# First attention with the keys' product folded into the queries' weights, and idle products in three stretches of a two-layer transformer kernel

## The chip, the cores and the metric

The kernel runs on one core of one Trainium2 chip, as one program. The metric is the device time of one execution in microseconds (us), lower is better. Every time here is of the same inputs.

## What is computed

Two layers over x of 8 sequences x 512 tokens x 128 features, all in 32-bit floats. The functions that matter here (the feed-forward parts are a top-1 mixture of 16 experts of 128 x 512 x 128, and one of 4 experts):

```python
def _L0_attn_ref(x, Wq, bq, Wk, bk, Wv, bv, Wo, bo):   # x is layer-normalised
    Q = x @ Wq.T + bq
    K = x @ Wk.T + bk
    V = x @ Wv.T + bv
    scores = jnp.einsum('bqd,bkd->bqk', Q, K) / jnp.sqrt(d)
    scores = scores * _gaussian_mask(x.shape[1], x.dtype)   # one factor per key
    attn = jax.nn.softmax(scores, axis=-1)
    return jnp.einsum('bqk,bkd->bqd', attn, V) @ Wo.T + bo

x = x + _L0_attn_ref(_layernorm(x, axis=-1), ...)
x = x + _L0_ffn_ref(_layernorm(x, axis=-1), ...)     # 16 experts, capacity 256 tokens
x = x + _L1_attn_ref(_layernorm(x, axis=-1), ...)    # one head of 128
x = x + _L1_ffn_ref(_layernorm(x, axis=-1), ...)     # attention of 16 heads of 8, then 4 experts, chosen by floor(key) mod 4
```

Layer normalisation here has no learned scale or shift, so the 128 features of a normalised token sum to zero.

## The kernel before, in words

Six stages follow each other. Each of the five engines has its own program, written out by hand (TensorE is PE, VectorE is DVE, ScalarE is ACT, GpSimd is POOL, SyncE is SP and issues most DMAs). An engine runs its instructions in the written order; semaphores join the engines. The order of the code is the order of the work: there is no scheduler.

1. First attention (0 to about 132 us): `one_head_pe`, `one_head_act`, `one_head_dve`, `one_head_pool`, called with `gated=True`. The loop is over 8 batches `it` of 512 tokens, cut in T=4 tiles of 128. Ahead of it `keep_busy(bank[6], 3 * D, 4)` (L1871) lets PE multiply the identity with weights while the first tokens are normalised; nothing reads its result. Per batch: PE transposes the normalised tokens (L321), ACT copies them to `xnT` (L482), PE makes the queries (L328) and the keys (L334), ACT copies the queries to `qT` with their bias (L486), and DVE makes `kT` from the keys' PSUM bank: plus `bk`, times the Gaussian mask, which carries the factor 1/sqrt(128) (`k_copy`, L618). Then come scores (L373), the row maximum on DVE (L623), exp on ACT (L500), transposes of the probabilities (L383), their copy (L507), and the mix with the values (L396). From `it` = 2 on each batch also carries the gate of the first experts for the batch two before it: logits on PE (L296), a chain of small DVE operations (`logits`, `choice`, L552 to L569), and the ranks on PE (L305 to L310), which wait for the one-hot tile `oh` of that chain. In DVE's order `k_copy` of the next batch stands behind `choice`, and in PE's the next batch's scores stand behind the ranks.
2. The first experts (about 148 to 208 us): `first_pe` and its like. An indirect DMA of POOL per tile (L775) sorts the tokens.
3. Second attention (about 222 to 320 us): the same functions, `gated=False`. Here the keys' product is folded already (`wqk`, L718), since this attention has neither bias nor mask.
4. The heads (320 to 676 us): `heads_pe` and its like. 256 steps `u`, and a lead of LEAD=13 steps ahead of them (u from -13 to -1). `units(u)` says which units a step holds, and all engines walk the same list. An "S" unit is two score products of PE (L1054) into a pair of PSUM banks, and a row maximum over both by DVE (L1274, 256 of them); two pairs of banks go round, so PE can be two S units ahead of DVE. A "T" unit is the turned product (L1065), with exp on ACT (L1149). "xT" (L1098), "Q", "K" (L1102) and "V" (L1107) make the next batch's operands; V of the first batch stands in the lead, at u = 4 - LEAD. `halves(u)` and `mix` (L1079) add the weighted values up in bank 7 (`MIX`). At `key_step` ACT sums the router's products (`key_sums`, L1178), DVE chooses the expert (`choose`), and PE makes the ranks ("RK", L1015 to L1027); for the last batch this is at u = 244.
5. The last results and their router (676 to about 691 us), in `second_pe`: `results(0)`, `results(1)` (L1581), `turned_results` (L1588), `turn(0)` (L1550), `outputs` (L1594), then the loop over units.
6. The second experts (to the end): 19 units of 256 tokens. Per unit PE does `hidden(u)` (L1558), `turn(u + 1)` (L1550) and `outer(u - 1)` (L1571); ACT does `relu(u)` (L1627) and then `rows_copy(u + 1)` (L1617), which `hidden(u + 1)` needs. Behind `outer(0)` PE makes the last ranks, which wait for DVE's `choose`.

```python
        def keep_busy(to, width, times):
            for _ in range(times):
                nc.tensor.matmul(to[:, 0:width], W("ident"), w_all[:, 0:width], start=True, stop=True)
```

Of the kernel before, what the change touches and what calls it, by code (L numbers as in the profile page):

```python
# [53 lines left out]
for name, width in (("ident", D), ("q0", D), ("k0", D), ("bq0", 1),  # L54
                    ("v0", D), ("o0", D), ("g0", E0), ("q1", D), ("k1", D), ("v1", D), ("qh", D), ("kh", D), ("vh", D),
                    ("oh", D), ("gauss", S), ("bk0", 1), ("bv0", 1), ("bvh", 1)):
    WCOL[name] = (at, at + width)
    at += width
WTOT = at
WFIRST = WCOL["bq0"][1]  # L60
# [15 lines left out]
def build(nc, x_in, w_in, r_in, c_in, pack0_in, pack1_in, out):  # L76
# [5 lines left out]
    with ctx:  # L82
# [201 lines left out]
        def one_head_pe(pe, s, layer, out_product):  # L284
# [39 lines left out]
            def queries_keys(it, start):  # L324
                pe.wait_ge(s["xT"], it + 1)
                if not start:
                    pe.wait_ge(s["x_out"], it * T - T + 1)
                nc.tensor.matmul(bank[1][:, :], W("q0") if gated else wqk[:, :], xnT[:, :], start=True, stop=True  # L328
                                 ).then_inc(s["q_ps"], 1)
                if not gated:  # L330
                    return
                if not start:
                    pe.wait_ge(s["x_out"], it * T - T + 2)
                nc.tensor.matmul(bank[2][:, :], W("k0"), xnT[:, :], start=True, stop=True).then_inc(s["k_ps"], 1)  # L334
# [96 lines left out]

            transposes(0, True)
# [32 lines left out]
        def one_head_act(act, s, bq, bv):  # L465
# [64 lines left out]

            x_copy(0, True)
# [12 lines left out]
        def one_head_dve(v, s, bk, mask):  # L544
# [71 lines left out]
            def k_copy(it):  # L616
                v.wait_ge(s["k_ps"], it + 1)
                nc.vector.scalar_tensor_tensor(out=kT[:, :], in0=bank[2][:, :], scalar=bk, in1=mask,  # L618
# [79 lines left out]
            if gated:  # L698
                nc.vector.memset(ohs[:, 0, :], 0.0).then_inc(GL["ohs"], 1)
            if gated:  # L700
# [253 lines left out]
        def units(u):  # L954

            if u < 0:
                at = [("S", (u + LEAD) // 8, (u + LEAD) % 8)]
                if u == 4 - LEAD:
                    at.append(("V", 0, 0))
# [71 lines left out]
        def heads_pe(pe):  # L1031
# [98 lines left out]
            for u in range(-LEAD, END):  # L1130
                for unit in units(u):
                    do(unit)
                for m, half in halves(u):
                    mix(m, half)
# [409 lines left out]
        def second_pe(pe, s):  # L1544
# [53 lines left out]
            pe.wait_ge(M["s_free"], len(S_NO))  # L1598
            results(0)
            results(1)  # L1600
            turned_results()
            turn(0)
            outputs()
            for u in range(U1 + 1):
                if u < U1:
                    hidden(u)
                if u + 1 < U1:
# [6 lines left out]
        def second_act(act, s):  # L1614
# [29 lines left out]
            rows_copy(0)  # L1644
            for u in range(U1 + 2):
                if u < U1:
                    relu(u)
                if u + 1 < U1:
# [172 lines left out]
        def _(act):  # L1821
# [3 lines left out]
            nc.scalar.copy(rinv[:, 0:1], W("bq0"))  # L1825
# [43 lines left out]
        def _(pe):  # L1869
            pe.wait_ge(first_weights, 16)  # L1870
            keep_busy(bank[6], 3 * D, 4)  # L1871
# [9 lines left out]
def lay_out(x):  # L1881
# [10 lines left out]
    put("q0", x["L0_attn_Wq"].T)  # L1892
    put("k0", x["L0_attn_Wk"].T)
# [79 lines left out]
```

## Time and profile before

| what | us |
|---|---|
| device time, median of 3 runs | 774.43 |
| the 3 runs | 771.9, 774.43, 778.91 |
| the profiled execution, its own time | 776.05 |
| its span, first to last instruction | 774.3 |
| PE busy / DVE busy / ACT busy | 704.8 / 574.9 / 487.3 |

The profiled execution's own time is 1.75 us above its span, for what lies around the first and the last instruction. The last 8 us of the span hold no work of PE, DVE or ACT. Mean granted TensorE clock over the span: 0.96 of full speed. The clock has two levels, 1.2 and 2.4 GHz, written 0.50 and 1.00.

### The profile page before, as it was taken

Reading aid. Unit: us, or ns where it says so; the run is one execution under the profiler, and the core shown is the slowest. Engines: PE = TensorE matmul, PEld = TensorE weight load, DVE = VectorE, ACT = ScalarE, POOL = GpSimd, SP = SyncE. Lnnn points to the kernel's source line nnn. Section 1 sums busy time; section 2 is a strip of 40 time slices with the busy share of each in tenths; the row PEclk is TensorE's granted clock in tenths of the full one; section 3 lists DMA queues with packets and bytes.
Section 4 is the critical chain, followed back from the end, with each engine's and each line's share of the span. In section 5 each row is a group of like instructions: output and inputs, shape, how many; then the busy total and the mean of one; then the engine's idle time right before and its main releaser. Section 6 shows DMA issues by size and latency. Waiting matters only on the chain.

```text
span 774.3 us, 15953 instructions
## 1 busy us (share of the span) xinstructions
PE 704.8 (91%) x5765; PEld 428.4 (55%) x5765; DVE 574.9 (74%) x1317; ACT 487.3 (63%) x1071; POOL 428.7 (55%) x502
## 2 busy tenths in 40 slices
PE   6999987899988999789999989999999989889991
PEld 3767666799846778523343424343343423379990
DVE  6578887233255764789989898989899899468762
ACT  2645544133124656359989888989789888846771
POOL 4366787600068865313183745868187845427874
PEclk9999999899999999869999999999899999999996
DMA  5899200187411001103040301313042321268850
GB/s 168 306 421 417 119 22 30 40 219 225 116 34 34 18 8 28 28 14 69 16 69 15 63 14 37 61 56 67 11 69 70 62 29 57 96 194 250 282 180 19
DMA packets 82158, 78.12 MB, mean 101 GB/s; under 512 B 54805, under 2 KB 72334, under 8 KB 79648
## 3 DMA queue, kind: packets, MB, share of 16 engines
q1 hardware_dynamic: 76992, 66.22, 30.0%
q0 software_dynamic: 4800, 9.82, 3.9%
q10 hardware_dynamic: 288, 1.06, 0.4%
q8 instruction: 46, 0.75, 0.4%
q14 instruction: 32, 0.26, 0.1%
HBM read 33.95 MB, written 31.68 MB: 85 GB/s over the span
## 4 chain that ended last, share of the span: by engine, by line
PE 52%; DVE 33%; issue 5%; POOL 4%; ACT 4%; DMA 1%; POOLq 0%; SPq 0%; DVEq 0%; ACTq 0%
DVE qrows L1274 26%; PE psum L373 6%; PE psum L1079 6%; PE psum L396 6%; PE psum L885 4%; PE psum L873 4%; PE psum L1065 3%; PE psum L383 3%; PE psum L1558 3%; PE psum L282 2%; ACT shared L1149 2%; PE psum L1571 2%; PE psum L1102 2%; PE psum L360 1%; PE psum L1107 1%
## 5 line engine op out<-in xcount | busy, mean ns | idle before, releaser
L1274 DVE TENSOR_REDUCE qrows<-psum 128x2 f16<-128x1024 f32 x256 | 296.1, 1223 | 15.8 <-PE psum L1054 14.5
L1149 ACT ACTIVATE shared<-psum 128x512 f32<-128x512 f32 x512 | 267.1, 602 | 46.9 <-PE psum L1065 44.4
L1079 PE MATMUL psum<-shared,vh 128*32 128x256 f32 x2048 | 164.5, 400 | 0.1
L1065 PE MATMUL psum<-qs,ks 32*128 32x512 f16 x512 | 143.4, 397 | 3.0 <-ACT shared L1149 3.0
L1054 PE MATMUL psum<-ks,qs 32*128 32x512 f16 x512 | 103.6, 405 | 12.3 <-DVE qrows L1274 11.4
L1065 PEld LDWEIGHTS psum<-qs,ks 32*128 32x128 f16 x512 | 41.8, 91 | 111.9 <-ACT shared L1149 70.7
L500 ACT ACTIVATE pr<-psum,nmax 128x512 f32<-128x512 f32 x64 | 44.1, 689 | 67.0 <-DVE nmax L623 65.5
L396 PEld LDWEIGHTS psum<-vv,pr 128*128 128x128 f32 x512 | 65.6, 192 | 21.2 <-issue 20.8
L1079 PEld LDWEIGHTS psum<-shared,vh 128*32 128x32 f32 x2048 | 42.8, 109 | 55.6 <-issue 40.4
L785 POOL DMA_INDIRECT x_rows<-expert_rows,slot_all x32 | 33.0, 1033 | 70.0 <-DMA expert_rows<-yo 61.4
L396 PE MATMUL psum<-vv,pr 128*128 128x128 f32 x512 | 67.7, 276 | 0.0
L1378 POOL TENSOR_TENSOR qT<-qT,r_all 128x512 f32<-128x512 f32 x7 | 8.9, 1267 | 98.6 <-ACT qT L1155 98.6
L623 DVE TENSOR_REDUCE nmax<-psum 128x1 f32<-128x512 f32 x64 | 43.3, 686 | 21.1 <-PE psum L373 20.9
L507 ACT COPY pr<-psum 128x512 f32<-128x512 f32 x64 | 37.7, 589 | 20.2 <-PE psum L383 20.0
L1780 POOL DMA_INDIRECT out<-yo,ids x38 | 39.1, 1030 | 13.0 <-issue 8.5
L1054 PEld LDWEIGHTS psum<-ks,qs 32*128 32x128 f16 x512 | 24.3, 91 | 37.5 <-DVE qrows L1274 23.8
L383 PE MATMUL psum<-w_all,pr 128*128 128x128 f32 x256 | 39.0, 275 | 3.4 <-ACT pr L500 3.4
L635 DVE SCALAR_TENSOR_TENSOR x_rows<-psum,rinv,x_rows 128x128 f32<-128x128 f32 x64 | 22.2, 350 | 26.2 <-PE psum L396 24.7
L1440 POOL DMA_INDIRECT slots<-x_rows,slot_all x28 | 27.7, 990 | 23.7 <-DVE slot_all L1216 16.0
L775 POOL DMA_INDIRECT slots<-x_rows,slot_all x32 | 31.8, 992 | 10.6 <-issue 8.6
L383 PEld LDWEIGHTS psum<-w_all,pr 128*128 128x128 f32 x256 | 30.5, 143 | 12.8 <-issue 8.2
L926 DVE TENSOR_SCALAR pr<-psum,shared 128x256 f32<-128x256 f32 x32 | 14.0, 479 | 30.1 <-PE psum L873 30.1
(276 smaller groups left out, 1326.4 us busy)
## 6 DMA issues: line engine op xcount, KB each, us to landing
slots<-rg SPq DMA_DIRECT2D x17, 1040.0 KB, 26.8
shared<-experts SPq DMA_DIRECT2D x30, 578.0 KB, 4.7
rg<-slots SPq DMA_DIRECT2D x19, 260.0 KB, 4.0
vh<-experts SPq DMA_DIRECT2D x5, 578.0 KB, 4.2
x_rows<-x SPq DMA_DIRECT2D x8, 256.0 KB, 2.8
slots<-rg SPq DMA_DIRECT2D x2, 1024.0 KB, 6.2
rg<-slots SPq DMA_DIRECT2D x16, 128.0 KB, 2.5
expert_rows<-yo SPq DMA_DIRECT2D x16, 128.0 KB, 4.2
```

Of the source, the lines that this page charges most:

```text
L373: nc.tensor.matmul(bank[4 + t % 2][:, :], qT[:, t * P:(t + 1) * P], kT[:, :] if gated else xnT[:, :], start=True, stop=True).then_inc(s["s ...
L383: ins = nc.tensor.transpose(bank[6 + t % 2][:, c * P:(c + 1) * P], pr[:, t % 2, c * P:(c + 1) * P], W("ident"))
L396: ins = nc.tensor.matmul(bank[Z_BANK[t]][:, 0:D], prT[:, t % 2, c * P:(c + 1) * P], vv[:, c, :], start=(c == 0), stop=(c == T - 1))
L500: nc.scalar.activation(pr[:, t % 2, :], bank[4 + t % 2][:, :], ACT.Exp, bias=nmax[:, t:t + 1], accum_out=rsum[:, t:t + 1]).then_inc(s["p"], 1)
L507: nc.scalar.copy(prT[:, t % 2, :], bank[6 + t % 2][:, :]).then_inc(s["pt"], 1)
L623: nc.vector.tensor_reduce(nmax[:, t:t + 1], bank[4 + t % 2][:, :], AX, ALU.max, negate=True).then_inc(s["nmax"], 1)
L1054: ins = nc.tensor.matmul(bank[first + a], qs1[rows, par, g, t, :], ks[rows, par, g, :, :], start=True, stop=True)
L1065: nc.tensor.matmul(x, ks[rows, n // G % 2, n % G, c, :], qs2[rows, n % 2, :], start=True, stop=True).then_inc(s["t_full"], 1)
L1079: ins = nc.tensor.matmul(MIX[32 * j:32 * j + 32, part], vh[:, n // G % 2, at:at + 32], ptm[:, m % 4, j, part], start=(n % 2 == 0 and c == ...
L1149: ins = nc.scalar.activation(ptm[:, m % 4, k % 4, :], x, ACT.Exp, scale=SCALE_H)
L1274: return nc.vector.tensor_reduce(qrows[:, n // G % 2, n % G, t, 32 * j + 24:32 * j + 57:32], pair, AX, ALU.max, negate=True)
L1780: nc.gpsimd.indirect_dma_start(out=out, out_offset=bass.IndirectOffsetOnAxis(ap=ids[:, u % NI, t:t + 1], axis=0), in_=yo[:, u % NX, t, :], ...
```

## The change

- The queries' and the keys' weights come in untransposed. In the start, DVE adds to each row of the keys' weights a constant, so that the row sums to `bk` (the old sum is taken off, 1/128 of the difference goes to each column). PE multiplies the queries' weights with that, and makes one more column for `bq`; ACT copies both over the queries' weights and bias. A query is then the old query times the keys' weights. The normalised token has features that sum to zero, so adding 1 to each of them (the 1.0 in the new `k_copy`) brings in `bk`.
- So the keys' product (L334) goes in all 8 batches, and `k_copy` reads `xnT` in place of the PSUM bank: it waits for `xT` in place of `k_ps`, and both its inputs are in SBUF.
- `bk0` moves into the first piece of the weights' DMA (386 columns for 385).
- The idle products in the start are 12 of 128 columns in place of 4 of 384.
- The heads' lead: V goes from u = 4 - LEAD to u = 1 - LEAD; one idle product of 256 columns stands behind each S unit from u = -11 to -2.
- At u = 244 PE waits for the last S unit's maximum and makes three idle products of 256 columns, ahead of the mix.
- In the results: idle products of 256 columns (one ahead of `results(0)`, two behind `results(1)`) and two of 128 columns behind `turn(0)`; `turn(1)` goes ahead of `hidden(0)` on PE, and `rows_copy(1)` ahead of `relu(0)` on ACT.

```diff
@@ queries_keys
+                if gated and start:
+                    pe.wait_ge(A["fold"], 3)
                 nc.tensor.matmul(bank[1][:, :], W("q0") if gated else wqk[:, :], xnT[:, :], start=True, stop=True
                                  ).then_inc(s["q_ps"], 1)
-                if not gated:
-                    return
-                if not start:
-                    pe.wait_ge(s["x_out"], it * T - T + 2)
-                nc.tensor.matmul(bank[2][:, :], W("k0"), xnT[:, :], start=True, stop=True).then_inc(s["k_ps"], 1)
@@ one_head_pe, ahead of transposes(0, True)
+            if gated:
+                pe.wait_ge(A["fold"], 1)
+                nc.tensor.matmul(bank[1][:, 0:D], W("q0"), W("k0"), start=True, stop=True)
+                nc.tensor.matmul(bank[1][:, D:D + 1], W("k0"), W("bq0"), start=True, stop=True).then_inc(A["fold"], 1)
@@ one_head_act, ahead of x_copy(0, True)
+            if gated:
+                act.wait_ge(A["fold"], 2)
+                nc.scalar.copy(w_all[:, WCOL["q0"][0]:WCOL["bq0"][1]], bank[1][:, 0:D + 1]).then_inc(A["fold"], 1)
@@ one_head_dve
             def k_copy(it):
-                v.wait_ge(s["k_ps"], it + 1)
-                nc.vector.scalar_tensor_tensor(out=kT[:, :], in0=bank[2][:, :], scalar=bk, in1=mask,
+                v.wait_ge(s["xT"], it + 1)
+                nc.vector.scalar_tensor_tensor(out=kT[:, :], in0=xnT[:, :], scalar=1.0, in1=mask,
                                                op0=ALU.add, op1=ALU.mult).then_inc(s["k"], 1)
...
                 nc.vector.memset(ohs[:, 0, :], 0.0).then_inc(GL["ohs"], 1)
+                v.wait_ge(first_weights, 16)
+                rest = nmax[:, 0:1]
+                then(nc.vector.tensor_reduce(rest, W("k0"), AX, ALU.add))
+                then(nc.vector.scalar_tensor_tensor(out=rest, in0=rest, scalar=-1.0, in1=bk, op0=ALU.mult, op1=ALU.add))
+                nc.vector.scalar_tensor_tensor(out=W("k0"), in0=rest.broadcast_to([P, D]), scalar=1.0 / D, in1=W("k0"),
+                                               op0=ALU.mult, op1=ALU.add).then_inc(A["fold"], 1)
@@ units
-                if u == 4 - LEAD:
+                if u == 1 - LEAD:
                     at.append(("V", 0, 0))
@@ heads_pe
                 for unit in units(u):
                     do(unit)
+                if 1 - LEAD < u < -1:
+                    keep_busy(MIX, PAIR, 1)
+                if u == STEPS - 32 + key_step(B - 1):
+                    pe.wait_ge(s["s_free"], S_NO["S", B * G - 1, 7] + 1)
+                    keep_busy(bank[1], PAIR, 3)
                 for m, half in halves(u):
                     mix(m, half)
@@ second_pe
+            keep_busy(bank[3], PAIR, 1)
             results(0)
             results(1)
+            keep_busy(bank[3], PAIR, 2)
             turned_results()
             turn(0)
+            keep_busy(bank[3], P, 2)
             outputs()
+            turn(1)
             for u in range(U1 + 1):
                 if u < U1:
                     hidden(u)
-                if u + 1 < U1:
+                if 1 <= u < U1 - 1:
                     turn(u + 1)
@@ second_act
             rows_copy(0)
+            rows_copy(1)
             for u in range(U1 + 2):
                 if u < U1:
                     relu(u)
-                if u + 1 < U1:
+                if 1 <= u < U1 - 1:
                     rows_copy(u + 1)
@@ the start of PE
-            keep_busy(bank[6], 3 * D, 4)
+            keep_busy(bank[6], D, 12)
@@ lay_out
-    put("q0", x["L0_attn_Wq"].T)
-    put("k0", x["L0_attn_Wk"].T)
+    put("q0", x["L0_attn_Wq"])
+    put("k0", x["L0_attn_Wk"])
```

PE's order in the start of the kernel, before: idle products (L282), transposes, queries (L328), keys (L334), four small products, the first scores (L373).

```order
L282 MATMUL psum<-w_all 128x384 x4
L321 MATMUL psum<-w_all,xn 128x128 x4
L328 MATMUL psum<-xnT,w_all 128x512
L334 MATMUL psum<-xnT,w_all 128x512
L436 MATMUL psum<-w_all 128x128
```

And of the change (line numbers have moved; L431 and L432 are the fold, L330 the queries):

```order
L282 MATMUL psum<-w_all 128x128 x12
L431 MATMUL psum<-w_all 128x128
L432 MATMUL psum<-w_all 128x1
L321 MATMUL psum<-w_all,xn 128x128 x4
L330 MATMUL psum<-xnT,w_all 128x512
L437 MATMUL psum<-w_all 128x128
```

Two products have come ahead of the transposes, and one of 512 columns has gone behind the queries.

PE's order in the heads' lead, before: the S units' products (L1054), and V (L1107) behind the fifth unit.

```order
L1054 MATMUL psum<-ks,qs 128x512 x10
L1107 MATMUL psum<-w_all,atT 128x128 x4
L1054 MATMUL psum<-ks,qs 128x512 x16
L1065 MATMUL psum<-qs,ks 128x512
L1054 MATMUL psum<-ks,qs 128x512 x2
```

And of the change (L1064 are the S units, L1117 is V, L282 the idle products):

```order
L1064 MATMUL psum<-ks,qs 128x512 x4
L1117 MATMUL psum<-w_all,atT 128x128 x4
L1064 MATMUL psum<-ks,qs 128x512 x2
L282 MATMUL psum<-w_all 128x256
L1064 MATMUL psum<-ks,qs 128x512 x2
L282 MATMUL psum<-w_all 128x256
```

V now stands behind the second S unit, where PE had nothing to do but wait for DVE, and idle products fill the waits from the third unit on.

PE's order from the results to the first unit's second half, before (L1581, L1588 and L1594 are the results, L1550 a unit's transposes, L1558 its hidden layer):

```order
L1581 MATMUL psum<-w_all,otm 128x128 x8
L1588 MATMUL psum<-w_all,ath 128x128 x4
L1550 MATMUL psum<-w_all,rg 128x128 x2
L1594 MATMUL psum<-w_all,atT 128x128 x4
L1558 MATMUL psum<-exT,vh 128x256 x4
L1550 MATMUL psum<-w_all,rg 128x128 x2
L1558 MATMUL psum<-exT,shared 128x256 x4
```

And of the change:

```order
L282 MATMUL psum<-w_all 128x256
L1596 MATMUL psum<-w_all,otm 128x128 x8
L282 MATMUL psum<-w_all 128x256 x2
L1603 MATMUL psum<-w_all,ath 128x128 x4
L1565 MATMUL psum<-w_all,rg 128x128 x2
L282 MATMUL psum<-w_all 128x128 x2
L1609 MATMUL psum<-w_all,atT 128x128 x4
L1565 MATMUL psum<-w_all,rg 128x128 x2
L1573 MATMUL psum<-exT,vh 128x256 x4
L1573 MATMUL psum<-exT,shared 128x256 x4
```

The second unit's transposes have moved ahead of the first unit's hidden layer, so the two hidden layers stand back to back.

## Rows read from the trace of the kernel before

**Rows 1.** The page, granted clock in 40 slices of the span, tenths of full speed.

```profile
PEclk9999999899999999869999999999899999999996
```

**Rows 2.** The page, the chain that ended last, by line.

```profile
DVE qrows L1274 26%; PE psum L373 6%; PE psum L1079 6%; PE psum L396 6%; PE psum L885 4%; PE psum L873 4%; PE psum L1065 3%; PE psum L383 3%; PE psum L1558 3%; PE psum L282 2%; ACT shared L1149 2%; PE psum L1571 2%; PE psum L1102 2%; PE psum L360 1%; PE psum L1107 1%
```

**Rows 3.** The chain in order of time, second batch: start us, us, what.

```profile
24.83 0.86 PE psum L334 x2
25.69 0.89 PE psum L396 x8
```

**Rows 4.** Timeline, first attention, PE and DVE: start, us, engine, line, [idle before].

```profile
97.03 1.05 PE L396 MATMUL psum<-vv,pr 128*128 128x128 f32 x8
98.59 0.20 PE L305 MATMUL psum<-oh,c_all 128*128 128x64 f16 x1 [0.51 <-DVE oh L567]
98.65 0.75 DVE L618 SCALAR_TENSOR_TENSOR kT<-psum,w_all 128x512 f32<-128x512 f32 x1
99.50 0.67 PE L373 MATMUL psum<-kT,qT 128*128 128x512 f32 x1 [0.60 <-issue]
```

**Rows 5.** L563 (ns min/median/max, x8), then DVE beside POOL on the timeline.

```profile
L563 DVE TENSOR_TENSOR wide<-lg,r_lmax x8: 218/1078/1306, 50.4 to 136.4; 128x64 f32<-128x64 f32 x8
...
94.58 1.01 POOL L256 TENSOR_TENSOR rstd<-var,neg_half 128x4 f32<-128x4 f32 x1
95.54 0.23 DVE L556 TENSOR_TENSOR wide<-lg,r_lmax 128x64 f32<-128x64 f32 x1
98.10 1.06 POOL L775 DMA_INDIRECT slots<-x_rows,slot_all  x1 [0.16 <-issue]
98.31 0.23 DVE L567 TENSOR_TENSOR oh<-r_all,r_best 128x64 f16<-128x64 f32 x1
```

**Rows 6.** Timeline of the start, PE and DVE.

```profile
4.13 5.30 PE L282 MATMUL psum<-w_all 128*128 128x384 f32 x8 [4.13 <-DMA w_all<-weights]
9.27 0.60 PE L321 MATMUL psum<-w_all,xn 128*128 128x128 f32 x4
10.54 1.13 PE L328 MATMUL psum<-xnT,w_all 128*128 128x512 f32 x2 [0.68 <-ACT xnT L482]
13.46 0.29 DVE L715 TENSOR_TENSOR r_all<-psum,r_all 128x128 f32<-128x128 f32 x1
```

**Rows 7.** Heads' lead, PE and DVE; then a stretch: PE busy, clock, DMA share, GB/s.

```profile
327.34 14.97 DVE L1274 TENSOR_REDUCE qrows<-psum 128x2 f16<-128x1024 f32 x13 [0.99 <-PE psum L1054]
343.50 1.23 DVE L1274 TENSOR_REDUCE qrows<-psum 128x2 f16<-128x1024 f32 x1 [1.18 <-PE psum L1054]
...
325.00:343.00 18.00, 13.64 (x68) 0.50 0.07 15
```

**Rows 8.** The last key sums, PE and ACT.

```profile
661.89 1.07 PE L1079 MATMUL psum<-shared,vh 128*32 128x256 f32 x16
662.90 0.39 PE L1065 MATMUL psum<-qs,ks 32*128 32x512 f16 x2
663.98 4.07 ACT L1149 ACTIVATE shared<-psum 128x512 f32<-128x512 f32 x8
```

**Rows 9.** The results and the first units, PE and DVE.

```profile
680.82 1.45 PE L1594 MATMUL psum<-w_all,atT 128*128 128x128 f32 x8 [0.46 <-ACT atT L1643]
682.07 3.32 PE L1558 MATMUL psum<-exT,vh 128*128 128x256 f32 x8
686.58 2.00 PE L1558 MATMUL psum<-exT,shared 128*128 128x256 f32 x8 [0.97 <-ACT exT L1617]
...
689.78 0.17 DVE L1204 TENSOR_TENSOR oh<-r_all,r_ef 128x16 f16<-128x16 f32 x1
```

**Rows 10.** Two of PE's waits, at 16.39 and at 457.44, and the clock behind.

```profile
18.07 0.66 PE L383 MATMUL psum<-w_all,pr 128*128 128x128 f32 x4 [1.67 <-ACT pr L500]
...
459.24 0.19 PE L1015 MATMUL psum<-oh,c_all 128*128 128x32 f16 x1 [1.80 <-DVE qrows L1274]
461.00:463.00 2.00, 2.00 (x20) 0.50 0.00 0
```

More of the change, by code:

```diff
@@ L53 @@
 at = 0
-for name, width in (("ident", D), ("q0", D), ("k0", D), ("bq0", 1),
+for name, width in (("ident", D), ("k0", D), ("q0", D), ("bq0", 1), ("bk0", 1),
                     ("v0", D), ("o0", D), ("g0", E0), ("q1", D), ("k1", D), ("v1", D), ("qh", D), ("kh", D), ("vh", D),
-                    ("oh", D), ("gauss", S), ("bk0", 1), ("bv0", 1), ("bvh", 1)):
+                    ("oh", D), ("gauss", S), ("bv0", 1), ("bvh", 1)):
     WCOL[name] = (at, at + width)
@@ L59 @@
 WTOT = at
-WFIRST = WCOL["bq0"][1]
+WFIRST = WCOL["bk0"][1]
 RCOL = {}
@@ L1824, in _ @@
             act.wait_ge(first_weights, 16)
-            nc.scalar.copy(rinv[:, 0:1], W("bq0"))
+            nc.scalar.copy(rinv[:, 0:1], W("ident")[:, 0:1])
             one_head_act(act, A, W("bq0"), W("bv0"))
```

## The prediction

> **What bounds the kernel now.** I read the chain that ended last first [rows 2]: it runs through PE and DVE, with DVE's row maxima of the heads (L1274) alone a quarter of the span. So no engine bounds the whole; each stage has its own limit, and an edit is worth what the last wait of its own stage gives back. Then the clock's line on the page [rows 1]: nearly full speed, with dips. Then the chain and the timeline at each place that the change touches. In the first attention the chain is PE's in the first batches, and from the third on it goes through DVE's gate operations and the ranks. In the heads it is DVE's. In the results and the second experts it is PE's again. A measurement of this kernel tells about 1% (7.7 us) from no change, since the three runs shown lie 7 us apart.
>
> **The change part by part.** The sum is made against the profiled execution, 776.05 us by its own time, which lies 1.6 us above the median shown (774.43).
>
> *The keys' product, second and third batch.* The chain passes straight through L334, 0.86 us, and goes on with a mix on the same engine [rows 3]. Without it the mix and the scores come 0.86 us earlier, since DVE's new `k_copy` then needs only `xnT`, which ACT wrote before the queries began. What is late next is the copy of the queries, which ends just before the mix does. Two batches: -1.7 us.
>
> *The keys' product, later batches.* Here DVE ends the wait. The mix on PE starts at 97.03, PE then idles until the ranks at 98.59, waiting 0.51 for `oh`; DVE makes `kT` from 98.65 for 0.75, and the scores begin at 99.50, right behind it [rows 4]. The product that goes stands ahead of the mix, so PE's wait grows by 0.86 and nothing else moves. In five such batches the 4.3 us of PE work that vanish are worth nothing. `k_copy` itself may be a little quicker, with its addend a constant; I take 0 to -0.06 each, and 0.2 in all. So most of what the title promises is hidden anyway.
>
> *A rule against this.* `k_copy` now has two SBUF inputs. L563, such an operation on 64 columns, takes 218 ns at least, yet 1078 in the median: five of its eight stood behind a wide POOL operation. But L556 ran in 0.23 under POOL's L256, and L567 in 0.23 under an indirect DMA's issue [rows 5]; these are what POOL does where `k_copy` stands from the fourth batch on. I therefore take no cost, and keep 0.86 us per batch (L563's median less its minimum) as the other end. The Trainium skill, SBUF — State Buffer, section "SBUF: two separate sides", says that DVE with two SBUF inputs and a GpSimd operation that reads SBUF hold one port pair in turn, whichever starts first for its whole length. The rows of L563 agree, and L556's short one shows that it does not bite on every POOL operation.
>
> *The start.* PE's idle products take 5.30 us at half clock, the transposes follow at 9.27, the queries at 10.54, and DVE's first copy behind the four small products at 13.46 [rows 6]. The new idle products have the same columns. Added are the fold (two products, about 0.4 us in front of the transposes, since one of 128 columns takes two passes of 0.11 by rows 3), and ACT's copy of 129 columns ahead of `x_copy`. I put the queries 0.6 late. Then L334's 0.86 goes from in front of the four small products, and `k_copy` no longer stands in front of DVE's first copy. Net -0.2, between -0.8 (the fold hidden) and +1.0 (narrow products that load their weights more often run slower at half clock, and the clock rises later). DVE's three added operations start with the weights at 4.1 and, at some 0.25 each like L556 [rows 5], hold the tokens' statistics up by 0.1 or so; the normalisation is hidden behind the idle products, which run until 9.27 anyway.
>
> *The heads' lead.* DVE is the bound and stood idle 0.99 us before 327.34, because V ran at half clock between two S units, and 1.18 us before 343.50, where the transposes of the second batch did [rows 7]. All of 325 to 343 ran at half clock [rows 7]. V moves into PE's wait behind the second S unit: -1.0. DVE needs 14.97/13 = 1.15 us per S unit; PE's S unit and an idle product (two passes of 256 columns, 0.43 by the rate of rows 3) fit in at full clock. If the clock stays up, the transposes and Q cost DVE about 0.2 and 0.1 less than they leave now, so I take 0.9 of the 1.18. At half clock the idle product takes 0.86 and still roughly fits, as PE is two units ahead. Sum -1.9, between -0.5 and -2.2.
>
> *The last key sums.* The mix at 661.89 is followed by T units at 662.90, and ACT takes the first of them at 663.98 [rows 8]. Three idle products cost 3 x 0.43 = 1.3 us between the T units and that mix, and DVE's maximum is no wait. The next T then starts at 664.2, and ACT, which needs it some 0.3 after its start, is 0.5 late. From there on PE and ACT are both full, so it stays. The clock did not fall here in this trace, so nothing comes back: +0.5, between 0 and +1.3.
>
> *The results.* `outputs` took 1.45 us, partly at half clock, `hidden(0)` 3.32 for what `hidden(1)` does in 2.00, and `hidden(1)` waited 0.97 for ACT's copy of its rows [rows 9]. The added products lie in PE's waits for ACT and DVE. With the clock up and `turn(1)` ahead, `hidden(0)` starts at 682.0, and two hidden layers of 1.75 (2.00 with the last one's way out of the array), two transposes of 0.1 and `outer(0)`, 1.8 as a sum of 16 passes of 0.11, end near 687.5, where they now end at 688.6 + 2.0 = 690.6. But the ranks behind it wait for `oh`, which ends at 689.95 [rows 9] through a chain of DVE and POOL that starts at `outputs` and so gains only its half-clock share, 0.4. So PE goes on at 689.85 in place of 690.8: -1.0, and two of the three microseconds won turn into a new wait. Between -1.4 and +0.5 (the new `turn(1)` waits for its rows, and ACT with it).
>
> *The clock in the new waits.* Ahead of 459.24 PE waited 1.80 us, with only the light ranks behind, and the clock fell [rows 10]; the dip in the 29th of the 40 slices (542 to 561 us) lies at a later batch's key sums [rows 1]. Ahead of 18.07 it waited 1.67 between full products and nothing fell [rows 10]. The new waits are of that size: 0.51 + 0.86 = 1.4 and then the light ranks and 0.60 in five batches [rows 4], and about 2.1 before the last ranks. A fall costs about 3.32 - 2.00 = 1.3 us where PE is the bound [rows 9]. No row has such a wait between full products with light ranks inside. So 0 falls and 6 falls are the ends, 0 to +7.9; the nearest row on full products (18.07) had none, the nearest with ranks had one. I take one: +1.3.
>
> Sum: -1.7 - 0.2 - 0.2 - 1.9 + 0.5 - 1.0 + 1.3 = -3.2 us. 776.05 - 3.2 = 772.85; against the median, 774.43 - 3.2 = 771.2. That is the forecast.
>
> **The rivals.**
> - *No fall in the new waits.* For it: the wait of 1.67 at 18.07. Against: the key sums. The sum is -4.5: 769.9.
> - *The clock falls in all or nearly all of the new waits* (the slower side). The place is PE between the mix and the scores of batches four to eight, and before the last ranks; the price is 1.3 each. From four falls on it eats the gain of 4.5, and with six the kernel is 3.4 slower: 777.8. For it: the key sums of rows 10, and of the dip in rows 1. Against: there many of the products around were light.
> - *The port.* Each `k_copy` of batches two to eight waits for a wide POOL operation: the two gains of 0.86 go, and five batches lose 0.86. -3.2 + 1.7 + 0.2 + 4.3 = +3.0: 777.4. For it: L563. Against: what POOL does at 98.10.
> - *The lead does not do what it is written for*: its products are too thin for the clock, only V's move counts: 774.43 - 2.3 = 772.1.
> - *The fold is exposed in the start*, and the idle products at the key sums cost all of 1.3: +1.2 + 0.8: 773.2.
>
> The Trainium skill, TensorE: Matmul & The Clock Gate, part 4, says that transposes do not count as PE being busy for the clock. By it the results of before, mostly transposes, had little that counts, and the added plain products are worth more than their time; that would make the clock in the results safer and leave the sum as it is, and no row here separates transposes from products.
>
> **How the numbers follow.** The forecast has 0.44, no fall 0.20, falls throughout 0.12, the port 0.05, the lead 0.10, the exposed start 0.09. Only the case of no falls, with the best end of lead and start on top, reaches 7.7 us; with the spread of the runs I give faster by over 1% 0.12. Slower by over 1% needs the falls or the port and a bad median: 0.06. Within 1%: 0.82. The range goes from 766.5 (no fall, and the good ends: 4.5 + 0.6 + 0.3 + 0.5 + 0.4, less 1.6 for a low median) to 777.5 (falls throughout or the port).
>
> **What would show it.** Right: in the second and third batch the scores start 0.86 us earlier after the queries; from the fourth on the period per batch stays as it is, with PE idle 1.4 before the ranks; `k_copy` takes 0.69 to 0.75; no idle time of DVE around 326, and 1.00 as the clock from 323 to 343; T units half a microsecond late behind the key sums; `outer(0)` followed by a wait of 2 us for `oh`. Wrong: `k_copy` over 1 us (port); dips of the clock between 50 and 125 us or at 690 (falls); a `k_copy` that PE waits for in the second batch; heads that still start at half clock.

## The result, and the profile after

The changed kernel takes 777.76 us (median of 20 runs, 771.39 to 782.50) against 774.53 us (20 runs, 771.48 to 781.10): ratio 1.0035, 95% interval [1.0019, 1.0052]. It is slower by 0.35%. The forecast was 3.2 us faster; the kernel is some 3 us slower. The profiled execution took 775.81 us by its own time and spans 774.0 us, so it is one of the changed kernel's quicker ones, and its trace shows less loss than the median has.

The page of the changed kernel, granted clock and busy time:

```profile
PE 705.8 (91%) x5805; PEld 433.1 (56%) x5805; DVE 575.0 (74%) x1320; ACT 488.2 (63%) x1072; POOL 429.1 (55%) x502
...
PEclk9999998899999999859999999999999999999996
```

Against [rows 1] the 17th and 18th slices (310 to 348 us) read 85 where they read 86, so the clock still falls in the heads' lead, which the new idle products were to prevent. The granted clock is 0.50 from 324.4 to 344.9 us here, and was from 323.1 to 343.6 before. The dip of before in the 29th slice is absent in this execution, though no product of the change stands there: in the trace of before the clock fell behind key sums at 459.7, 545.0 and 633.8 us, in this one at none of them. From the 19th row maximum of the heads to the last, the changed kernel's execution took 315.4 us and the other 318.0. So the two spans (774.0 and 774.3) are nearly equal only because this execution won 2.6 us by luck there.

PE's timeline, changed kernel: start, us, [idle before]. The second batch, the gated wait of a batch in the middle, the heads' lead, the last key sums, the results:

```profile
24.05 1.02 PE L330 MATMUL psum<-xnT,w_all 128*128 128x512 f32 x2
24.91 1.05 PE L393 MATMUL psum<-vv,pr 128*128 128x128 f32 x8
25.85 1.98 PE L370 MATMUL psum<-kT,qT 128*128 128x512 f32 x4
...
78.84 1.05 PE L393 MATMUL psum<-vv,pr 128*128 128x128 f32 x8
81.25 0.20 PE L305 MATMUL psum<-oh,c_all 128*128 128x64 f16 x1 [1.36 <-DVE oh L571]
...
82.10 3.65 PE L370 MATMUL psum<-kT,qT 128*128 128x512 f32 x4 [0.54 <-issue]
...
323.07 0.39 PE L1064 MATMUL psum<-ks,qs 32*128 32x512 f16 x2
323.39 0.70 PE L282 MATMUL psum<-w_all 128*128 128x256 f32 x2
...
329.07 0.61 PE L1064 MATMUL psum<-ks,qs 32*128 32x512 f16 x2
329.61 1.22 PE L282 MATMUL psum<-w_all 128*128 128x256 f32 x2
330.77 0.60 PE L1064 MATMUL psum<-ks,qs 32*128 32x512 f16 x2
...
661.61 1.56 PE L282 MATMUL psum<-w_all 128*128 128x256 f32 x6
...
682.48 1.89 PE L1573 MATMUL psum<-exT,vh 128*128 128x256 f32 x8
684.21 1.89 PE L1573 MATMUL psum<-exT,shared 128*128 128x256 f32 x8
690.33 0.18 PE L1025 MATMUL psum<-oh,c_all 128*128 128x16 f16 x1 [2.22 <-DVE oh L1219]
...
690.59 1.97 PE L1573 MATMUL psum<-exT,shared 128*128 128x256 f32 x8
```

In the second batch the mix follows the queries directly, where L334 stood between them [rows 3]: the forecast gain. At 81.25 PE waits 1.36 for `oh`, as forecast; before, this kind of wait was 0.51 [rows 4]. The four scores behind it take 3.65 us, where the four of the second batch take 1.98: the clock fell. At the last such wait, at 113.17 and of 1.41, it did not: the same gap brings a fall in some places and not in others. In the lead the distance from one S unit to the next is 330.77 - 329.07 = 1.70 us, against 1.13 to 1.15 for a row maximum. PE is now the slower of the two.

DVE's timeline, changed kernel, the new `k_copy` of the third batch and the row maxima of the lead:

```profile
35.18 0.91 DVE L622 SCALAR_TENSOR_TENSOR kT<-xnT,w_all 128x512 f32<-128x512 f32 x1
...
321.80 5.78 DVE L1289 TENSOR_REDUCE qrows<-psum 128x2 f16<-128x1024 f32 x5
329.72 1.23 DVE L1289 TENSOR_REDUCE qrows<-psum 128x2 f16<-128x1024 f32 x1 [0.46 <-PE psum L1064]
331.41 1.23 DVE L1289 TENSOR_REDUCE qrows<-psum 128x2 f16<-128x1024 f32 x1 [0.46 <-PE psum L1064]
...
345.83 1.23 DVE L1289 TENSOR_REDUCE qrows<-psum 128x2 f16<-128x1024 f32 x1 [0.60 <-PE psum L1064]
```

DVE waits 0.46 us for PE ahead of seven maxima in a row (two of them are shown), where before there was one wait of 0.99 [rows 7]. The maximum at 345.83 is the 19th of the heads, and before the 19th started at 343.50 [rows 7]: 2.3 us later, though the first maximum of the heads began at nearly the same time in both (320.67 and 320.61).

PE in three stretches of the changed kernel, then in one of the kernel before (start and end, length, PE busy with its number of products, clock, DMA share, GB/s):

```profile
40.00:125.00 85.00, 74.65 (x498) 0.98 0.56 227
82.00:85.00 3.00, 2.90 (x4) 0.52 0.61 241
327.00:343.00 16.00, 15.14 (x48) 0.50 0.04 8
```

The kernel before:

```profile
40.00:125.00 85.00, 78.53 (x517) 1.00 0.54 221
```

From 327 to 343 PE is 95% busy, and the clock is 0.50 for all of it: at half clock the idle products fill PE, hold DVE up, and in this stretch did not bring the clock back. Between 40 and 125 us, where the kernel before shows no fall, 3.9 us of PE's work are gone and the granted clock has one hole, the one at 82.

### The profile page after: what moved, and what is told of

Same layout as the page of the kernel before. It is cut to its first block, busy times and chain, and to the rows that moved or that the text cites. A ratio compares the mean times of both kernels' runs of the same rounds, so it can differ in the third digit from the quotient of the medians.

```text
span 774.0 us, 16037 instructions
## 1 busy us (share of the span) xinstructions
PE 705.8 (91%) x5805; PEld 433.1 (56%) x5805; DVE 575.0 (74%) x1320; ACT 488.2 (63%) x1072; POOL 429.1 (55%) x502
## 4 chain that ended last, share of the span: by engine, by line
PE 49%; DVE 34%; issue 6%; POOL 4%; DMA 3%; ACT 2%; SPq 0%; POOLq 0%; DVEq 0%; ACTq 0%
DVE qrows L1289 26%; PE psum L370 7%; PE psum L393 6%; PE psum L1089 5%; PE psum L895 4%; PE psum L883 4%; PE psum L380 3%; PE psum L1075 3%; PE psum L1586 2%; PE psum L1573 2%; PE psum L282 2%; PE psum L1112 2%; ACT shared L1164 2%; PE psum L357 1%; PE psum L1064 1%
## 5 line engine op out<-in xcount | busy, mean ns | idle before, releaser
L1089 PE MATMUL psum<-shared,vh 128*32 128x256 f32 x2048 | 160.4, 392 | 0.1
L1064 PE MATMUL psum<-ks,qs 32*128 32x512 f16 x512 | 101.4, 396 | 7.3 <-DVE qrows L1289 5.5
L282 PE MATMUL psum<-w_all 128*128 128x256 f32 (+2 forms) x124 | 41.9, 488 | 4.0 <-DMA w_all<-weights 4.0
L1064 PEld LDWEIGHTS psum<-ks,qs 32*128 32x128 f16 x512 | 24.4, 91 | 35.6 <-DVE qrows L1289 14.7
```

Of the source, the lines that this page charges most:

```text
L1064: ins = nc.tensor.matmul(bank[first + a], qs1[rows, par, g, t, :], ks[rows, par, g, :, :], start=True, stop=True)
L1089: ins = nc.tensor.matmul(MIX[32 * j:32 * j + 32, part], vh[:, n // G % 2, at:at + 32], ptm[:, m % 4, j, part], start=(n % 2 == 0 and c == ...
```

## The experiments

Two theories stood at the outset. *The lead*: the idle products of the heads' lead cost the time, since at half clock an S unit (0.54) and an idle product (1.16) need more than DVE's 1.13. *The falls*: the fold opens waits on PE, and falls of the clock behind them take back what it gives. A rival to both was the key sums' products.

**The lead's products taken out** (V stays at its new place).

```diff
-                if 1 - LEAD < u < -1:
-                    keep_busy(MIX, PAIR, 1)
```

> The changed kernel with V still moved forward in the heads' lead, but without the ten idle products there; everything else of the change stays. Theory L (at half clock an S unit and an idle product take 1.69 us, longer than DVE's row maximum of 1.13, so the idle products themselves hold DVE up): about 4 us faster than the change, DVE idle before the lead's row maxima gone, ratio to the kernel before near 0.998. Rival F (falls of the clock in the first attention's longer waits make the loss): no faster than the change, ratio 1.003.

772.47 us (12 runs); ratio to before 0.998 [0.996, 1.0001], where the changed kernel has 1.0035. The lead's products cost 0.0055 of 774.5, or 4.3 us by the ratios (5.3 by the medians), and the two intervals do not overlap. The lead theory expected 0.998. The traces show the place: from the start of the heads' first row maximum to the start of the 19th the changed kernel takes 25.16 us, this one 21.78, although the clock is at 0.50 for 20.5 us in both.

**The fold alone**, on the kernel before (with the narrow products of the start).

> The kernel before with the fold in the first attention alone (its start with the 12 narrow idle products too). Theory L: the fold gains 2 to 3.5 us (start 1.4, two batches 0.86 each, less a fall or so), ratio 0.996 to 0.998. Rival F: one to three falls of the clock between 50 and 125 us cost as much as the fold wins, ratio 1.000 to 1.004.

774.75 us; 1.0007 [0.9985, 1.0030]. No gain of the change's title part can be seen, though its gain in the second and third batch is in the trace. Something takes it back.

**The key sums' products taken out** of the changed kernel.

```diff
-                if u == STEPS - 32 + key_step(B - 1):
-                    pe.wait_ge(s["s_free"], S_NO["S", B * G - 1, 7] + 1)
-                    keep_busy(bank[1], PAIR, 3)
```

> The changed kernel without the wait and the three idle products at the last key sums (u = 244). Both theories: 0.5 to 0.8 us faster than the change (ACT no longer waits 0.68 for its first T unit behind the key sums). If the products hold a clock that would fall otherwise, it is slower instead.

778.19 us; 1.0037 [1.0009, 1.0064]. The changed kernel is at 1.0035: taking them out gives nothing that can be seen in the times. In the changed kernel's trace ACT does wait behind them, as its timeline shows:

```profile
664.53 4.03 ACT L1164 ACTIVATE shared<-psum 128x512 f32<-128x512 f32 x8 [0.68 <-PE psum L1075]
```

The interval is wide enough to hide such a price, and the traces give it: from the end of the last row maximum to the start of the heads' last long mix (32 products) it takes 13.45 or 13.46 us in the four traces with these products and 12.66 to 12.68 in the nine without. So they cost 0.8 us. In none of the nine did the clock fall between 638 and 677 us, so there was no fall for them to prevent. They are a small part of the result, not its cause.

**The lead alone**, on the kernel before: V early, and the ten idle products.

> The kernel before with the lead's part alone: V three steps earlier, ten idle products. Theory L: 1.5 to 3 us slower than before (V's move gives 1.0, the products at half clock take 3 to 4), ratio 1.002 to 1.004, row maxima every 1.69 us from the fall on. Rival F: 1 to 2 us faster, ratio 0.998.

775.53 us; 1.0026 [1.0001, 1.0051]. The twelve runs fall into two groups of six, 772.96 to 774.98 and 776.07 to 781.43. PE in the lead of its profiled execution, and DVE's row maxima there:

```profile
324.00:330.00 6.00, 5.38 (x22) 1.00 0.00 0
330.00:336.00 6.00, 4.56 (x23) 1.00 0.11 22
336.00:340.00 4.00, 3.08 (x19) 0.61 0.02 3
```

```profile
321.64 19.48 DVE L1276 TENSOR_REDUCE qrows<-psum 128x2 f16<-128x1024 f32 x17
```

Here the clock held until about 337 and 17 maxima follow each other at 1.15 with no wait. Two more kept traces have the ten products of 256 columns: in that of the kernel without the key sums' products the clock held until 337.4, in that of the filled gaps (below) until 332.3. The first of them:

```profile
322.77 19.48 DVE L1286 TENSOR_REDUCE qrows<-psum 128x2 f16<-128x1024 f32 x17
```

So in three of four traces the products kept the clock up for some 15 us from the first row maximum on; in the eight traces without any it fell within 3.3 us. But that gained nothing: from the first row maximum to the 19th these three take 21.79, 21.79 and 21.76 us, and three kernels with V early and no products, at half clock, 21.78, 21.79 and 21.79. DVE was the bound in all six. Only the fourth trace, the changed kernel's, pays: 25.16, or 3.4 us more. That the two groups of times are these two courses is argued, not shown run by run; the groups' medians lie 5.2 us apart, more than these 3.4, so something else differs as well. Why the clock fell at 324.4 in the changed kernel's trace and held in the others, no run settles.

**The gaps filled**: in the changed kernel, three idle products of 256 columns stand in PE's wait between the mix and the ranks.

```diff
                 if gated and it >= 2:
+                    if not last:
+                        keep_busy(bank[0][:, PAIR:2 * PAIR], PAIR, 3)
                     gate_ranks(it - 2)
```

> The changed kernel with three idle products of 256 columns (1.3 us) put into PE's wait ahead of the ranks in the first attention's batches two to six, where the keys' product used to be a part of PE's work. Theory F (the wait that the fold opened lets the clock fall): no fall between 40 and 125 us any more, each of the one to three falls of the profiles so far cost 1.1 to 1.6 us, so 2 to 3 us faster than the change, ratio to before near 1.000. Rival (the falls there come and go whatever PE does, and the fold simply gains less than reckoned): no faster than the change, ratio 1.003.

772.58 us; 0.9995 [0.9973, 1.0017]: 3.1 us less by the ratios than the changed kernel. PE's timeline in the same batch as above, then its stretch 40 to 125:

```profile
77.49 1.05 PE L393 MATMUL psum<-vv,pr 128*128 128x128 f32 x8
78.38 1.46 PE L282 MATMUL psum<-w_all 128*128 128x256 f32 x6
79.90 0.20 PE L305 MATMUL psum<-oh,c_all 128*128 128x64 f16 x1
...
80.75 1.96 PE L370 MATMUL psum<-kT,qT 128*128 128x512 f32 x4 [0.55 <-issue]
```

```profile
40.00:125.00 85.00, 80.11 (x534) 1.00 0.55 222
```

The idle time now holds 1.46 us of products that nobody needs, the ranks come 2.4 us behind the mix as they did (79.90 - 77.49; 81.25 - 78.84 in the changed kernel), the scores take 1.96 in place of 3.65, and the clock is full throughout.

**Narrow products in the lead**: 128 columns in place of 256.

```diff
-                    keep_busy(MIX, PAIR, 1)
+                    keep_busy(MIX, P, 1)
```

> The changed kernel with the ten idle products of the lead 128 columns wide in place of 256. Theory L (their length at half clock is what costs): an S unit and a product take about 1.2 us at half clock, so DVE's period stays near 1.15 whatever the clock does, and 2 to 4 us come back, ratio 0.998 to 1.000. Rival (any idle product in front of the S units costs, by the queue): no faster than the change.

774.41 us; 0.9994 [0.9973, 1.0014]. The price is the size of the product. PE's timeline in its lead, at half clock, and DVE's:

```profile
331.52 0.61 PE L1064 MATMUL psum<-ks,qs 32*128 32x512 f16 x2
332.06 0.80 PE L282 MATMUL psum<-w_all 128*128 128x128 f32 x2
332.78 0.61 PE L1064 MATMUL psum<-ks,qs 32*128 32x512 f16 x2
```

```profile
325.45 20.10 DVE L1289 TENSOR_REDUCE qrows<-psum 128x2 f16<-128x1024 f32 x17
```

From the S unit to the product's start 0.54, and 0.72 from there to the next S unit, in place of 1.16: the period is 1.26 at half clock in place of 1.70. So 128 columns, in two passes, cost 0.44 there, and 0.28 of each product does not shrink with its width. The 17 maxima take 20.10 us, where 17 took 19.48 in the trace above. By the ratios 3.2 us (1.0035 less 0.9994) of the lead's 4.3 come back: at half clock they do little harm now.

**Filled, without lead and key products** (and with five idle products more ahead of the last ranks).

```diff
                 if u == 1:
+                    keep_busy(bank[6][:, PAIR:2 * PAIR], PAIR, 5)
                     rank_products(len(ROUNDS) - 1, bank[6]).then_inc(Z["ranks_ps"], 1)
```

> All that the runs so far speak for: the change without the lead's and the last key sums' idle products, with the waits of the first attention filled as in e5, and with five idle products of 256 columns ahead of the last ranks. Theories L and F add up: 5.3 us for the lead, 2 to 3 for the waits, about 770 us, ratio 0.994 to 0.995. If F is wrong, ratio 0.998 as without the lead's products alone.

770.53 us (6 runs, 768.47 to 771.72); 0.9951 [0.9933, 0.9968]. It is faster than both kernels, by 0.5% than the kernel before. The theories had said 0.994 to 0.995.

**The results alone**, on the kernel before.

> The kernel before with the results' part alone (idle products there, the second unit's transposes and their copy moved forward). From the two profiles: from the last copy of otm to the last ranks 0.6 us less, and a wait of 2.2 us for the one-hot tile; ratio 0.999, between 0.998 and 1.001. If the clock falls behind that new wait: ratio 1.001.

774.82 us; 1.0004 [0.9992, 1.0017]. Its PE timeline at the last ranks, and a stretch:

```profile
679.01 1.89 PE L1558 MATMUL psum<-exT,vh 128*128 128x256 f32 x8
...
686.87 0.18 PE L1015 MATMUL psum<-oh,c_all 128*128 128x16 f16 x1 [2.23 <-DVE oh L1204]
...
687.13 3.65 PE L1558 MATMUL psum<-exT,shared 128*128 128x256 f32 x8
```

```profile
687.00:690.00 3.00, 3.00 (x17) 0.52 0.48 178
```

The first hidden layer takes 1.89 where it took 3.32 [rows 9]: the clock is up. But the five traces without this part have 3.32, 3.28 and 2.12 and, in the fold alone and the lead alone, 1.89 as well; all eight with it have 1.89. So the part takes away a fall that comes in some executions only. PE then waits 2.23 for `oh`, and behind this wait the next hidden layer takes 3.65. Five of the seven traces that have the part and no filler there have such a fall (3.39 to 3.66 in place of 1.97). The part moves the slow stretch from ahead of the wait to behind it.

**The fold with its gaps filled**, on the kernel before: the fold-only kernel plus the three idle products.

> The kernel before with the fold alone, and the first attention's waits ahead of the ranks filled with idle products. Theory F: what the fold really gives once the clock holds, 3.0 us (start 1.1, second and third batch 1.8, k_copy 0.05 each), ratio 0.996. If it is 0.999 or more, something else than the clock eats the fold's gain.

771.18 us; 0.9946 [0.9920, 0.9971], against 1.0007 [0.9985, 1.0030] without the fill. This pair shows the theory of the falls most clearly: 15 idle products, no other edit, 0.6% less time. So the fold with its gaps filled is worth 4.2 us by the ratio (2.2 to 6.2), 3.0 forecast. PE from 40 to 125 us, the fold alone and then filled:

```profile
40.00:125.00 85.00, 74.24 (x502) 0.98 0.56 226
```

```profile
40.00:125.00 85.00, 80.59 (x540) 1.00 0.55 224
```

The fold-only kernel's profiled execution spans 771.3 us, a quick one (its median is 774.75), and shows a single fall there; the count of falls in its slower executions is not in any record. All thirteen kept traces side by side, with the start of the heads' first row maximum. Up to there the kernels differ by the fold and its filler alone:

| kernels | falls from 40 to 125 us | heads begin at, us |
|---|---|---|
| without the fold (4 traces) | 0, 0, 0, 0 | 319.8 to 320.8 |
| with it, gaps open (5) | 1, 1, 1, 3, 4 | 319.1, 320.7, 321.6, 323.6, 324.3 |
| with it, gaps filled (4) | 0, 0, 0, 0 | 317.6, 317.7, 317.7, 318.9 |

**V's move alone**, on the kernel before.

> The kernel before with V moved three steps forward in the lead and nothing else. DVE's idle 0.99 us goes: 1.0 us faster, ratio 0.9985 to 0.999. If V's move is what lets the clock fall or adds a wait, 1.000 or more.

774.20 us; 0.9988 [0.9960, 1.0017]. The centre is -0.9 us, near the forecast -1.0, but the interval holds no change too. DVE's timeline:

```profile
321.95 19.48 DVE L1274 TENSOR_REDUCE qrows<-psum 128x2 f16<-128x1024 f32 x17
342.61 1.23 DVE L1274 TENSOR_REDUCE qrows<-psum 128x2 f16<-128x1024 f32 x1 [1.18 <-PE psum L1054]
```

The wait of 0.99 inside the maxima is gone, the 1.18 behind them stays [rows 7]. From the first maximum to the 19th it takes 21.79 us for 22.89 in the trace of before: V's move gives its 1.0 us, and the times are too wide to show it.

**The last ranks unfilled**: the filled kernel without the five products ahead of the last ranks.

> The kernel of e7 without the five idle products ahead of the last ranks. If the clock falls behind that 2.2 us wait in part of the runs (it did in one profile of the results alone), 0.5 to 1.5 us slower than e7 in the median, ratio 0.996 to 0.997; if not, the same as e7, 0.995.

771.45 us; 0.9955 [0.9932, 0.9977]. This does not differ from the filled kernel's 0.9951, so the times don't show what the five are worth. The hidden layer behind the last ranks, in this kernel and then in the filled one:

```profile
682.50 3.54 PE L1570 MATMUL psum<-exT,shared 128*128 128x256 f32 x8
```

```profile
685.02 1.97 PE L1570 MATMUL psum<-exT,shared 128*128 128x256 f32 x8
```

The clock fell here without them and not with them, in one trace of each.

The parts add up: fold +0.0007, V and lead products +0.0026, results +0.0004 make 1.0037, and the key sums' 0.8 us would make it 1.0047, where the whole change has 1.0035. Each part has an interval of some 0.002 to either side, so no effect between the parts is needed to explain the result, and a small one isn't excluded.

## Why the prediction was wrong

**The step that failed** is in the heads' lead: "At half clock the idle product takes 0.86 and still roughly fits, as PE is two units ahead." The S unit takes 0.54, the product 1.16 to the next S unit, together 1.70, against a DVE period of 1.13 to 1.15. Two units of lead are used up at once and then every maximum waits 0.46. The 0.86 was the full-clock estimate of 0.43 doubled. It leaves out the 0.3 us that pass beside the product's own columns before the next S unit starts; and even without them the sum is 0.54 + 0.86 = 1.40, which does not fit into 1.13. I knew that all of this stretch had run at half clock [rows 7], and sized the product for the case that it wouldn't. The lead was put at -1.9 us and measured +2.0 (1.0026, interval +0.1 to +3.9): 3.9 of the 5.9 us by which the sum missed (-3.2 against +2.7 by the ratio). Of the -1.9, V's -1.0 came (22.89 to 21.79). The other -0.9 was to come out of the wait of 1.18 at the second batch's transposes, with the clock up. In the three traces in which the products held the clock it had fallen again before those transposes, and the wait is 1.18, 1.18 and 1.15; in the one trace in which it was up there (back at 338.0, in the last kernel above) the wait is 0.59. The rival in which "only V's move counts" was nearer, but it had the products cost nothing, where they cost 2.9 us by the centres (1.0026 against V's 0.9988; the two intervals overlap) and 4.3 in the changed kernel, where they do not.

**The clock in the new waits** had the right mechanism and too small a size. It was put at one fall, +1.3. Filling the gaps gave 3.1 us in the changed kernel and 4.7 us (1.0007 against 0.9946) with the fold alone, a sum of two to four falls at 1.3. The price of one was sized well: between the scores at 82.10 and the next batch's PE takes 17.19 us, and 15.63 at the same place of the filled fold, 1.6 more; the other falls that can be read so cost 0.8 to 1.7. Their number was not: the table above has one to four of them in the five traces with open gaps, and five of the seven with the unfilled results part have one more behind the last ranks. Where it fell is what the prediction had no row for: waits "between full products with light ranks inside", here 1.3 to 1.5 us ahead of the ranks, the first 1.9 (without the fold 0.6 at most, the first 1.1), and 0.54 behind them.

**Second and third batch**: right. The scores start 25.85 - 24.05 = 1.80 us behind the queries, where they started 2.77 behind them (23.81 and 26.58 in the trace of before): 0.97 less, 0.86 forecast. **Later batches**: right where the clock held, the vanished 0.86 turned into waiting (0.51 to 1.36) and the time per batch stayed. What was sized too low is the price of the idle time that it leaves.

**`k_copy` and the port**: right. All eight, from the changed kernel's group:

```profile
L622 DVE SCALAR_TENSOR_TENSOR kT<-xnT,w_all x8: 657/692/905, 10.7 to 113.2; 128x512 f32<-128x512 f32 x8
```

One of them, the third batch's, stood beside a wide POOL operation and took 0.91, 0.21 over the median, the others about 0.69. The Trainium skill, SBUF — State Buffer, "SBUF: two separate sides", says that such an operation and a GpSimd operation that reads SBUF take turns at one pair of ports, each for its whole length. The 0.91 agrees in its direction but not in its size: POOL's L255, 1.04 us long, began at 34.50 and ended at 35.54, and `k_copy` ended at 36.09, 0.55 behind it and not 0.69 (the profile's spans of POOL are rough). The other seven met no wide POOL operation. The row of L556 that the prediction leant on was weak, since it overlapped POOL's L256 by only 0.05 us (95.54 against 94.58 + 1.01); but two of the new copies, at 24.09 and 51.43, lie wholly inside such an L256 and took 0.68 and 0.69. The rival "The port" is false here.

**The start** went better than forecast, in part by luck: the first maximum of the first attention came 1.44 us earlier in the profiled execution, against 0.2 forecast (0.24 to 1.63 over the nine traces with the fold). The timeline of the changed kernel's start, PE and then DVE:

```profile
3.96 4.38 PE L282 MATMUL psum<-w_all 128*128 128x128 f32 x24 [3.96 <-DMA w_all<-weights]
8.62 0.66 PE L321 MATMUL psum<-w_all,xn 128*128 128x128 f32 x4
9.95 1.13 PE L330 MATMUL psum<-xnT,w_all 128*128 128x512 f32 x2 [0.67 <-ACT xnT L483]
...
16.62 0.66 PE L380 MATMUL psum<-w_all,pr 128*128 128x128 f32 x4 [1.89 <-ACT pr L501]
17.11 1.77 PE L370 MATMUL psum<-kT,qT 128*128 128x512 f32 x2
```

```profile
12.01 0.29 DVE L725 TENSOR_TENSOR r_all<-psum,r_all 128x128 f32<-128x128 f32 x1 [0.68 <-PE psum L440]
```

The idle products took 4.38 us for the same columns that took 5.30 [rows 6], so the clock rose sooner (at 7.0 us for 9.1); but it rose anywhere from 6.9 to 9.7 in the nine traces with the narrow products and from 7.9 to 9.2 in the four with the wide ones, so most of this is chance. The fold then cost 0.44 ahead of the transposes (8.18 to 8.62), as forecast, and the first scores came 1.10 sooner behind the queries (11.86 - 9.95 for 13.55 - 10.54): 0.66 in all is the change's own. DVE's first copy comes at 12.01 for 13.46.

The prediction had taken the wait of 1.67 at 18.07 [rows 10] for one behind which nothing falls. With the fold this very wait is 1.89 (at 16.62), and the clock fell behind it, at 17.3: the second batch's scores start 13.99 us behind the first's (11.86 and 25.85), where 12.31 is usual with the fold. So 1.7 us were lost again. It fell there in four of the nine traces with the fold (at 17.1 to 17.6) and in none of the four without; the four are those in which the clock had risen earliest (6.9 to 7.4 us). The filler does not stand there and two of the four are filled kernels.

**The last key sums**: +0.5 forecast, +0.8 in the traces (13.45 for 12.66 us), which the times are too wide to show. **The results**: -1.0 forecast, +0.3 [-0.6, +1.3] measured. The wait was right (about 2.1 us forecast, 2.22 and 2.23 seen). The gain up to it was set against an execution in which the clock fell at `hidden(0)`: from the heads' last long mix to the transposes behind the next hidden layer after the ranks that one takes 18.34 us, the changed kernel 17.75, but the fold alone and the lead alone, without the part and without that fall, 17.82 and 17.81. So the part has next to nothing to win where the clock holds, and loses where it falls behind the new wait, as in the results-only kernel. The prediction had put that fall aside with the common one. In the changed kernel's own trace it did not fall there (690.59 takes 1.97).

Of the cases, "The clock falls in all or nearly all of the new waits" was the nearest: 777.8 against 777.76, on the slower side. But it got there by six falls; the changed kernel's own trace has two (at 17.3 and 82.1), the filling gives back two to four, and the lead's part, which this case still counted at -1.9, makes up the rest. So the agreement of the number is chance. It had 0.12.

## What to carry to other kernels

An idle product that is to keep the clock up must fit its gap at half clock too: add the real work and the filler, both at half clock as recorded, and compare with the period of the engine that is the bound. If it doesn't fit, the filler holds up the bound just when the clock has fallen. Ask also what a full clock would win there: in the lead it won nothing, since DVE was the bound at either clock (21.79 us with and without). And work that is taken off PE beside a bound that lies elsewhere leaves a gap with a price; put filler where the work was (three products in each of five gaps turned 1.0007 into 0.9946 here), and check the clock's row over the stretch before the work is called free.

## What the runs showed of the hardware

- A fall came behind waits of 1.3 to 1.9 us and 0.54 us with a few light fp16 ranks between them, with dense fp32 products on both sides: ten times in five traces with five such waits each, so not each time. With 1.1 us or less in place of the first, the kernels without the fold showed none between 40 and 125 us in four traces.
- Between full products the clock fell behind a wait of 1.88 or 1.89 us in four of nine traces (at 17 us), and behind one of 1.67 or 1.68 at the same place in none of four.
- In the changed kernel's lead the granted clock stayed at 0.50, the level of 1.2 GHz, from 324.4 to 344.9, though PE's records cover 15.14 of the 16 us from 327 to 343. The same instructions ran at 1.00 from 324 to 336 in the lead-only kernel's execution, and likewise in two others. What tells them apart, no run shows.
- At half clock an idle product of 256 columns (two passes) takes 1.16 us until the next S unit starts and one of 128 takes 0.72, so halving the columns does not halve the time.
